# A new order for five engines' lists in a fused cross-attention and feed-forward block

**Trace summary.** One profiled execution on the slowest core, in us unless ns is written; L12 is line 12 of the kernel. 1 busy time (PEld: TensorE's weight loads), 2 busy tenths in 40 slices (PEclk: granted clock), 3 DMA queues, 4 the chain that ended last, 5 costly groups with the idle time before them and its releaser, 6 DMA issues. The chain is left out here.

```text
span 356.3 us, 11776 instructions
## 1 busy us (share of the span) xinstructions
PE 289.5 (81%) x4578; PEld 213.2 (60%) x4578; DVE 267.6 (75%) x716; ACT 254.7 (71%) x337; POOL 201.3 (57%) x395
## 2 busy tenths in 40 slices
PE   1847758896999799979988998979996987785745
PEld 0845645684667666766767676847684675343322
DVE  2647959967898779976997699769985798597261
ACT  3658865786888778877889588959895697464341
POOL 6306684699538756684848484848486335512200
PEclk9989969998999899998999899989999899898565
DMA  7890023014000140005000500040003001100000
GB/s 251 253 295 11 3 68 114 15 40 158 2 15 18 36 173 0 29 19 187 0 29 17 191 0 15 29 160 6 15 32 107 2 16 32 48 2 29 29 2 29
DMA packets 19715, 22.06 MB, mean 62 GB/s; under 512 B 2144, under 2 KB 17632, under 8 KB 19424
## 3 DMA queue, kind: packets, MB, share of 16 engines
q1 hardware_dynamic: 18704, 21.06, 18.7%
q10 hardware_dynamic: 976, 0.53, 0.5%
HBM read 17.39 MB, written 4.19 MB: 61 GB/s over the span
## 5 line engine op out<-in xcount | busy, mean ns | idle before, releaser
L723 PE MATMUL gv_ps<-w_gv,z8T 128*128 128x512 bf16 x256 | 71.4, 415 | 1.3 <-ACT z8T L930 1.1
L1222 DVE SCALAR_TENSOR_TENSOR wraw<-gv_ps,cg,sg 128x1024 f32<-128x1024 f32 x32 | 40.9, 1278 | 22.2 <-ACT sg L939 13.1
L939 ACT ACTIVATE sg<-gv_ps,cg 128x1024 f32<-128x1024 f32 x32 | 35.6, 1113 | 26.3 <-PE gv_ps L723 26.3
L948 ACT ACTIVATE h<-wraw,hq 128x1024 int16<-128x1024 f32 x32 | 36.7, 1147 | 22.1 <-DVE hq L1241 21.6
L742 PE MATMUL ffn_ps<-w_out,h8T 128*128 128x256 bf16 x256 | 36.8, 292 | 11.2 <-ACT h8T L953 11.0
L723 PEld LDWEIGHTS gv_ps<-w_gv,z8T 128*128 128x128 bf16 x256 | 24.9, 105 | 29.0 <-issue 8.3
L1229 DVE TENSOR_REDUCE hmax<-wraw 128x1 f32<-128x1024 f32 x32 | 38.5, 1202 | 0.1
L405 POOL TENSOR_TENSOR xb<-xb,beta_b 128x256 f32<-128x256 f32 x32 | 22.8, 746 | 27.2 <-DMA xb<-x 27.2
L953 ACT ACTIVATE h8T<-ffn_ps 128x1024 bf16<-128x1024 int16 x32 | 32.4, 1014 | 7.8 <-PE ffn_ps L734 7.3
L659 PE MATMUL bank<-v_bd,probs 128*32 128x34 f32 x2048 | 28.1, 217 | 11.6 <-issue 5.6
L742 PEld LDWEIGHTS ffn_ps<-w_out,h8T 128*128 128x128 bf16 x256 | 24.0, 103 | 22.2 <-ACT h8T L953 17.4
(11 more groups left out here) (130 smaller groups left out, 731.0 us busy)
## 6 DMA issues: line engine op xcount, KB each, us to landing
y_out<-wraw SPq DMA_DIRECT2D x32, 128.0 KB, 1.7
x_t<-x SPq DMA_DIRECT2D x7, 512.0 KB, 4.0
ctx_t<-ctxT SPq DMA_DIRECT2D x14, 256.0 KB, 4.9
xb<-x SPq DMA_DIRECT2D x7, 512.0 KB, 4.7
wraw<-wgvT SPq DMA_DIRECT2D x2, 1024.0 KB, 8.1
wraw<-woutT SPq DMA_DIRECT2D x1, 1024.0 KB, 11.2
x_t<-x SPq DMA_DIRECT2D x2, 256.0 KB, 2.9
ctx_t<-ctxT SPq DMA_DIRECT2D x4, 128.0 KB, 3.9
```

What stands on the lines that cost most here:

```text
L723: mm = nc.tensor.matmul(gv_ps[:, part, half, :], z8T[:, i, t * P:(t + 1) * P], w_gv8[:, i, at:at + GROUP], start=i == 0, stop=i == KC - 1)
L939: nc.scalar.activation(sg[:, t % 2, :], gv_ps[:, 1, :, :].rearrange("p a n -> p (a n)"), ACT.Silu, scale=cg[:, t:t + 1]).then_inc(silu_rea ...
L948: nc.scalar.activation(h8[:, t % 2, :], h_t[:, t % 2, :], ACT.Copy, scale=hq[:, t % 2:t % 2 + 1]).then_inc(h8_ready, 1)
L1222: nc.vector.scalar_tensor_tensor(out=h_t[:, b, :], in0=gv_ps[:, 0, :, :].rearrange("p a n -> p (a n)"), scalar=cg[:, t:t + 1], in1=sg[:, b ...
```

**Timings so far.**

- median of 3 runs: 357.09 us (352.9 to 358.93)
- the profiled execution, its own time: 358.13 us
- its span in the profile: 356.3 us
- mean granted TensorE clock: 0.916 of full speed
- PE busy: 289.5 us, 81% of the span
- DVE busy: 267.6 us, 75%
- ACT busy: 254.7 us, 71%
- POOL busy: 201.3 us, 57%
- HBM traffic: 61 GB/s over the span

**Reference program.**

```python
# x, ctx: (64, 64, 256) f32; 16 heads of 16; mask picks which keys count
x = x + xattn(layernorm(x), ctx, mask)
x = x + ffn(layernorm(x))

def xattn(hs, ctx, mask):
    q, k, v = proj(hs, Wq, bq), proj(ctx, Wk, bk), proj(ctx, Wv, bv)
    s = clip(q @ k.T / 4, -50, 50)
    s = clip(where(mask, s, -10000), -50, 50)
    p = softmax(s); p = p / (p.sum() + 1e-8)
    delta = clip(residual_scale, 0, 0.3) * ((p @ v) @ Wo.T + bo)
    return (delta - mean) / sqrt(var + 1e-5) * gamma + beta

def ffn(x):
    h = x * rsqrt(mean(x * x) + 1e-5) * norm_w
    value, gate = split(bitlinear(h, w_gv))        # 2 x 1024 columns
    return x + bitlinear(value * silu(gate), w_out)

def bitlinear(a, w):       # a: 8-bit steps of each row's maximum
    scale = 127 / max(max(abs(a)), 1e-5)           # w: -1, 0, 1 times its mean size
    return (round(a * scale) / scale) @ ternary(w).T
```

**Modification.** Five lists get a new order, and one small operation goes. On GpSimd, the out projection's scales (`out_norm`, both halves) come before the last residual tile and `x_norm`; the next group's `ahead_norm` comes before the residual and the context split; the first half's `feed_scales` and all `residual_scales` move from the start of a step to the end of the one before. The multiply by `EPS / QB` that made `z_floor` is dropped: VectorE's `feed_step` now takes the maximum of `EPS * z_sd` and `zmax`, the factor 127 goes into `feed_quant`, and 1/127 into `c_gv`. SyncE loads `x` and the residual one group sooner. TensorE, ScalarE and VectorE have their steps interleaved anew.

```diff
 # SyncE
+            sp.wait_ge(xh_ready, nth(1, TILES, TILES - 1))
+            load_x(2)
+            sp.wait_ge(x1_ready, nth(0, TILES, TILES - 1))
+            load_xb(1)
+            sp.wait_ge(xh_ready, nth(2, TILES, TILES - 1))
+            load_x(3)
+            for f in range(LAST + 1):
+                k = f + 1
+                if k < LAST:
                     sp.wait_ge(ctx_split, nth(k, KC, 1))
                     load_ctx(k + 1)
+                for t in tiles(f):
+                    if t == 2 and k + 3 <= LAST:
+                        sp.wait_ge(xh_ready, nth(k + 2, TILES, TILES - 1))
+                        load_x(k + 3)
+                    if t == 2 and k < LAST:
+                        sp.wait_ge(x1_ready, nth(k, TILES, TILES - 1))
+                        load_xb(k + 1)
+                    store(f, t)
 # GpSimd, feed_norm and feed_scales
-                tt(z_sd[:, n], root3[:, 1, n], sq3[:, 1, n], ALU.mult).then_inc(sd3_done, 1)
-                tt(cs[:, n], root3[:, 1, n], c_gv[:, n], ALU.mult).then_inc(sd3_done, 1)
-                pool.wait_ge(sd3_done, nth(k, 2 * HALVES, 2 * j + 1))
-                tt(z_floor[:, n], z_sd[:, n], c_epsq[:, n], ALU.mult).then_inc(norm3_ready, 1)
+                tt(z_sd[:, n], root3[:, 1, n], sq3[:, 1, n], ALU.mult).then_inc(norm3_ready, 1)
+                tt(cs[:, n], root3[:, 1, n], c_gv[:, n], ALU.mult).then_inc(cs_ready, 1)
...
+                pool.wait_ge(cs_ready, nth(k, HALVES, j))
                 pool.wait_ge(zd_done, nth(k, HALVES, j))
 # GpSimd, step
-                for j in halves(f):
-                    feed_scales(f, j)
                 if attend and last(k) == TILES - 1:
                     clip_last(k)
-                for j in halves(f):
-                    residual_scales(f, j)
+                if 1 in halves(f):
+                    feed_scales(f, 1)
+                for i in range(TILES - 1):
+                    base(i)
+                if ahead:
+                    split_x(k + 1)
+                if far:
+                    ahead_norm(k + 2)
                 if attend:
                     residual(k)
-                for t in tiles(f):
-                    out_base(f, t)
-                if ahead:
-                    split_x(k + 1)
-                if attend:
-                    out_norm(k, halves(k)[0])
                 if ahead:
                     split_ctx(k + 1)
-                if attend and len(halves(k)) > 1:
-                    out_norm(k, 1)
+                if attend:
+                    for j in halves(k):
+                        out_norm(k, j)
+                base(TILES - 1)
                 if far:
-                    ahead_norm(k + 2)
                     x_norm(k + 2)
                 if attend:
                     feed_norm(k, halves(k)[0])
                 if ahead:
                     tops(k + 1)
-                if attend and len(halves(k)) > 1:
-                    feed_norm(k, 1)
+                if attend:
+                    if len(halves(k)) > 1:
+                        feed_norm(k, 1)
+                    if 0 in halves(k):
+                        feed_scales(k, 0)
+                    for j in halves(k):
+                        residual_scales(k, j)
 # TensorE, step
                 feed(gate, 0)
+                att(weigh, 3)
                 feed(value, 0)
-                att(weigh, 3)
+                att(av_turn, 0)
                 feed(gate, 1)
-                att(av_turn, 0)
+                att(av_turn, 1)
                 feed(value, 1)
-                att(av_turn, 1)
+                att(o_project, 0)
                 feed(gate, 2)
-                att(o_project, 0)
+                feed(h_turn, 0)
                 feed(value, 2)
-                feed(h_turn, 0)
                 att(o_project, 1)
                 feed(gate, 3)
                 nxt(q_project, 0)
+                feed(value, 3)
                 feed(down, 0)
-                feed(value, 3)
...
+                feed(h_turn, 3)
                 if far:
                     x_turn(k + 2, 0)
-                feed(h_turn, 3)
 # ScalarE, step
                 feed(silu, 0)
+                if ahead:
+                    x_highs(k + 1)
+                att(av_evac, 0)
                 feed(silu, 1)
-                att(av_evac, 0)
                 if ahead:
                     ctx_highs(k + 1)
-                    x_highs(k + 1)
                 feed(h_quant, 0)
                 att(av_evac, 1)
                 feed(silu, 2)
+                feed(h_evac, 0)
                 feed(h_quant, 1)
-                feed(h_evac, 0)
...
+                nxt(k_evac, 0)
                 feed(h_quant, 3)
-                nxt(k_evac, 0)
 # VectorE, feed_step and feed_quant
-                nc.vector.scalar_tensor_tensor(out=zd[:, n], in0=zmax[:, n], scalar=1.0 / QB, in1=z_floor[:, n],
+                nc.vector.scalar_tensor_tensor(out=zd[:, n], in0=z_sd[:, n], scalar=EPS, in1=zmax[:, n],
                                                op0=ALU.mult, op1=ALU.max).then_inc(zd_done, 1)
...
-                    nc.vector.tensor_scalar(z8[:, t, :], z_t[:, t, :], zq[:, t:t + 1], None, ALU.mult).then_inc(z8_ready, 1)
+                    nc.vector.tensor_scalar(z8[:, t, :], z_t[:, t, :], zq[:, t:t + 1], QB, ALU.mult, ALU.mult).then_inc(z8_ready, 1)
 # VectorE, step: the whole new list
                 att(share, 0)
                 att(share, 1)
                 att(normalise, 0)
                 att(share, 2)
                 att(normalise, 1)
                 att(normalise, 2)
                 att(share, 3)
                 att(normalise, 3)
                 if far:
                     ahead_stats(k + 2)
                 feed(hidden, 0)
                 if far:
                     ahead_aggregate(k + 2)
                 feed(hidden_max, 0)
                 feed(hidden_step, 0)
                 feed(hidden_recip, 0)
                 feed(hidden, 1)
                 feed(hidden_max, 1)
                 att(attend_out, 0)
                 feed(hidden_step, 1)
                 att(attend_stats, 0)
                 feed(down_scale, 0)
                 att(attend_aggregate, 0)
                 feed(hidden_recip, 1)
                 feed(down_scale, 1)
                 feed(hidden, 2)
                 att(attend_out, 1)
                 feed(hidden_max, 2)
                 att(attend_stats, 1)
                 feed(hidden_step, 2)
                 att(attend_aggregate, 1)
                 att(attend_centre, 0)
                 feed(hidden_recip, 2)
                 feed(feed_out, 0)
                 feed(hidden, 3)
                 att(attend_residual, 0)
                 feed(hidden_max, 3)
                 att(feed_stats, 0)
                 feed(hidden_step, 3)
                 feed(down_scale, 2)
                 feed(hidden_recip, 3)
                 feed(feed_out, 1)
                 att(attend_centre, 1)
                 att(feed_aggregate, 0)
                 att(attend_residual, 1)
                 att(feed_scale, 0)
                 att(feed_stats, 1)
                 att(feed_aggregate, 1)
                 att(feed_max, 0)
                 att(feed_scale, 1)
                 feed(feed_out, 2)
                 feed(down_scale, 3)
                 att(feed_max, 1)
                 nxt(clip, 0)
                 att(feed_step, 0)
                 att(feed_step, 1)
                 att(feed_recip, 0)
                 att(feed_recip, 1)
                 att(feed_quant, 0)
                 nxt(clip, 1)
                 att(feed_quant, 1)
                 feed(feed_out, 3)
                 nxt(clip, 2)
```

**Estimate beforehand.** The prediction took a loop through the engines, via GpSimd, to set each 37.3 us group, above TensorE's floor of 34.0 us. Seven steps saving 1.7 us each make 12 us: 357 - 12 = 345 us, range 334 to 355.

**Outcome.** Faster: a run takes 5.0% less time than it did.

The changed kernel took 337.89 us (median of 4 runs, 334.62 to 339.0) and the kernel before 358.01 us (4 runs, 352.9 to 360.27): a ratio of 0.950, 95% interval 0.935 to 0.966. The profiled execution, the fastest of the four, took 334.62 us, with a span of 332.8 us where the one before had 356.3 us. For the same 4,578 matmuls TensorE's busy time fell from 289.5 to 279.7 us, and the mean granted clock rose from 0.916 to 0.946.

What follows compares the result with a forecast made beforehand.

Steps and rivals of the forecast that it cites:

- The mechanism: Second half's statistics chain on GpSimd waits behind four `xh` tiles and the first half's chain, losing 3.4 us per group.
- The size: Gain between `zd` steps: 1.7 us per group, over seven full steps 12 us.
- the sum: Whole run: 7 x 1.7 = 12 us, taken from 357 us, gives 345 us.
- the cut to 1.7 us: VectorE's z, maximum and one clip come before `zd`, so 1.7 us per group is counted, not 3.4.
- The floor: TensorE, busy 34.7 of 38 us, bounds a group from below at 34.0 us per 37.3.
- The strongest way to slower: TensorE's first hidden tile stalls 3.6 us on ScalarE's quantisation in seven steps: 370 us; chance of slower 0.09.
- The small terms: Earlier loads worth little, since GpSimd merely stood there; the dropped floor multiply saves about 0.2 us.

**Why the prediction was right in its direction and short in its size.**

The main cause of the gain is that VectorE now takes two aggregates sooner, that of the attention's second half and that of the `x` two groups ahead. With these two alone moved they start 4.8 us after the third hidden tile, where before they started 7.6 and 8.9 us after it. GpSimd works its list in order. Before, it could begin the next `x` norm only when both had come, and so the scales of the second half's feed-forward norm queued behind four `xh` tiles; the quantised `z` came late, and TensorE stood for it once a group. The kernel before with these two aggregates moved, and of the rest only the statistics that one of them needs, took 343.7 us against 356.46 us; with the next `x`'s statistics moved as well it took 340.11 us against 358.34 us, a ratio of 0.952 (0.946 to 0.957). The full change gave 0.950 (0.935 to 0.966), 337.89 us against 358.01 us.

Point by point:

- **The mechanism was right.** The prediction said that the second half's norm chain loses 3.4 us in GpSimd's queue behind `xh`, and that earlier aggregates let `xh` end in time. In the changed kernel the chain starts 0.4 us after its statistics, where before it was 3.65 us.
- **The size was short: 1.7 us a group, 12 us in all, where 20.1 us came (358.01 - 337.89).** A group went from 37.27 to 33.72 us, 3.55 us less; seven groups of that are 25 us, an upper end, since the groups at the start and the end saved less. The prediction had cut 3.4 us to 1.7 us, on the ground that VectorE's own list would hold `zd` back. With the two aggregates alone moved that was right: from the second half's aggregate to `zd` the time fell from 6.68 to 5.07 us, by 1.61 us. But that group lost 3.12 us (37.27 to 34.15). The other half came behind `zd`, on the way to the first hidden tile of the feed-forward: 8.08 us before, 6.54 us then. The failed step is that the sum put this stretch at nothing. The full change saves it in other places: up to `zd` the time fell from 6.68 to 3.36 us, by nearly all of the 3.4 us, with one clip in that stretch where there were two, so for the full list the cut to 1.7 us was too deep; from the first hidden tile to the second half's aggregate it fell by 1.7 us (22.51 to 20.82 us); but from `zd` to the first hidden tile it takes 9.55 us, 1.5 us longer than before, with the next `x`'s statistics (1.39 us) now in that stretch.
- **The missing term is in the main TensorE's clock.** After the 2.22 us in which TensorE stood before the transposes of `z`, its granted clock was 0.50 (1.2 GHz) for about 3 us. There 128 small matmuls took 1.96 us, and the next eight wide ones 2.72 us; in the changed kernel they take 1.47 us and 1.02 + 1.04 us, at a granted clock of 1.00 (2.4 GHz). That is 0.49 + 0.66 = 1.15 us a group, beside 2.22 - 0.51 = 1.71 us of standing. With the two aggregates alone these matmuls take 1.46 and 1.89 us, 1.33 us less than before, which is most of the 1.5 us behind `zd`. Over the profiled runs the standing fell from 14.7 to 2.4 us and TensorE's busy time by 9.8 us. The Trainium skill says under "Matmul Optimizations" in "Perfetto Trace Analysis" that the matmul engine scales its power with its use, so that matmuls should run back to back; this trace agrees, with 0.50 after a stand of 2.22 us and 1.00 after one of 0.51 us. It was not so after every such stand: with only the next `x`'s statistics moved, two stands of 2.22 us were followed by 1.00 once and by 0.50 once. No run held the clock fixed, so its share is read from these rows and not isolated.
- **The floor was none.** The prediction took TensorE's 34.7 us of 38 us, 34.0 us a group, as what a group could not go below; the changed kernel needs 33.72 us, with TensorE busy for 36.74 of 38 us, 32.6 us a group. Matmuls at half clock count as busy for longer. The Trainium skill, "Perfetto Trace Analysis" under "Identifying the Most-Contended Engine", holds the matmul busy share for a bad measure of closeness to the peak, for another reason (pipelined instructions look smaller in the trace); here it erred the other way.
- **GpSimd's new order was not what counted.** The prediction credited the change's earlier start of the `x` norm to both lists. With GpSimd's list put back in the changed kernel the time was 338.15 us, that of the changed kernel: the old order does as well once its inputs come early.
- **The rest of the new lists pays for itself and no more.** VectorE's whole new list with all else as before took 350.93 us, and the changed kernel with TensorE's and ScalarE's old lists 351.44 us. In both TensorE waits up to 1.9 us a group for the first hidden tile (10.5 and 11.4 us in all), because VectorE now takes the last share of the attention first while the old TensorE list makes it later, and the next `x`'s statistics stand before the tile too. The new lists bring that down to 5.2 us between them, but the old ones with early aggregates and statistics had no more (5.5 us) and reached 340.11 us.
- **The strongest way to slower did not come.** It was a stall of up to 3.6 us a step, because TensorE turns the first hidden tile ahead of a value projection. The waits of TensorE's weight loads for that quantisation fell instead, from 4.7 to 2.9 us over the run, the longest from 3.6 to 2.3 us.
- **The small terms.** Early loads and the dropped floor multiply were not tried alone. The kernel with only the aggregates and statistics moved has neither and comes within 2.2 us of the changed one, so they add little here, as the prediction said of the loads.
- **Still open.** The two aggregates were not moved one at a time, though GpSimd's old list needs both before `xh`. TensorE's and ScalarE's new lists were not run with VectorE's old one.

**What to carry to other kernels.**

Where one engine's result sits in another engine's queue, ask first which inputs hold the work that stands before it, and move these in the list of the engine that makes them: here two aggregates with their statistics, on one list, gave within 2.2 us what five new lists gave. A stall of the engine that sets the pace can cost more than its own length, since the clock may fall after it, so look at the granted clock just behind it and don't take its busy time as a floor. When lists are reordered together, test the halves against each other: a list that fits its new partner can lose 11 us with the old one.

**What was not expected of the hardware.**

In the kernel before, a stand of TensorE of only 1.60 to 2.64 us before the transposes of `z` was followed by about 3 us at half clock in each of four groups in a row (mean granted clock 0.96 in four windows of 38 us from 98 us on), while stands of 0.33 and 0.51 us at the same place were followed by no fall (1.00 in the same windows of the changed kernel and of the one with the aggregates alone). The length of the stand does not settle it by itself. In the kernel with only the next `x`'s statistics moved, two stands of 2.22 us ended at 157.61 and 193.97 us: the granted clock was 1.00 from 158 to 161 us and 0.50 from 194 to 197 us. With VectorE's whole new list alone, stands of up to 1.90 us in the second tile left the clock at 1.00 in all four windows. What else the fall takes, no run here shows. In the middle of the run the aggregates alone took a group from 37.27 to 34.15 us; the stand is 2.22 - 0.33 = 1.9 us shorter, and the matmuls behind it 0.50 + 0.83 = 1.3 us (1.96 to 1.46 us, 2.72 to 1.89 us), together about the whole of it.
